# Second experts with weights split once and kept on chip, and first weights loaded ahead of the first experts

## The diff under test

The second experts get a stage of their own: 28 tiles of 128 rows. The weights of all four experts are loaded and split in the second router's stage, in 16 chunks of 128x1024 through a ring of four buffers, by ScalarE (high), VectorE and GpSimd (low, even and odd chunks), and stay on chip. TensorE reads a tile's place in them from a table into a register, and the matmuls' right operands are addressed by it. Tokens are now on the partitions in both products, so the hidden layer is 512 columns wide, its bias is a row spread over the partitions, and the gelu's result is transposed on TensorE before it is split. The first experts keep their form; their first two weights are loaded in the first route, where ScalarE and GpSimd split the first. The fold of the second attention's weights moves ahead of the first route's matmuls.

```diff
-ROWS1, SUB1 = 128, 3
-TILE1 = ROWS1 * SUB1
+TILE1 = 128
 TILES1 = (2 * S * B + E1 * (TILE1 - 1)) // TILE1
+FULL1 = -(-S * B // TILE1)
+W1 = DC * FFN
+WALL = W1 + FC * D
+PIECE = WALL // FC
+CHUNK = 1024
+CHUNKS = E1 * WALL // CHUNK
 RH = 2 * D
-SUBTILES = max(E0 * SUB0, TILES1 * SUB1)
+SUBTILES = max(E0 * SUB0, TILES1)
...
+def f0_piece(k):
+    at = [0, 2, 1, 3, 4, 5, 6, 7][k]
+    return slice(at * PIECE, (at + 1) * PIECE)
...
+            raw, w_hi, w_lo = keep.f0_raw, keep.f0_hi, keep.f0_lo
...
+            if not second:
+                for k in range(FC):
+                    c = f0_piece(k)
+                    pool.wait_ge(a_hi, k + 1)
+                    pool.tensor_tensor(w_lo[:, 0, c], raw[:, 0, c], w_hi[:, 0, c].bitcast(F32),
+                                       ALU.subtract).then_inc(g_lo, 1)
...
+                link(dve.tensor_scalar(keep.tile_base[A], te[A], float(E1 - 1), float(WALL), ALU.min, ALU.mult))
...
+                for k in range(2):
+                    sp.dma_start(raw[:, k, :], io.w_f0[k]).then_inc(ld_f[k], 16)
+                sp.wait_ge(ld_f[1], 16)
...
+                act.wait_ge(ld_f[0], 16)
+                for k in range(FC):
+                    act.copy(w_hi[:, 0, f0_piece(k)], raw[:, 0, f0_piece(k)]).then_inc(a_hi, 1)
...
             pe.wait_ge(g_ones, 1)
+            if not second:
+                pe.wait_ge(ld_w, 32)
+                for c in range(DC):
+                    for o in range(DC):
+                        mm = pe.matmul(ps_A[c][:, 0:D], wqk[:, o, c * P:(c + 1) * P], wqk[:, o, D:2 * D],
+                                       start=(o == 0), stop=(o == DC - 1))
+                mm.then_inc(folded, 1)
...
-            if not second:
-                pe.wait_ge(ld_w, 32)
-                for c in range(DC):
-                    for o in range(DC):
-                        mm = pe.matmul(ps_A[c][:, 0:D], wqk[:, o, c * P:(c + 1) * P], wqk[:, o, D:2 * D],
-                                       start=(o == 0), stop=(o == DC - 1))
-                mm.then_inc(folded, 1)
...
-def expert_tiles(nc, io, keep, second):
-    name = "f1" if second else "f0"
+def first_experts(nc, io, keep):
...
-                sp.dma_start(raw[:, b.u, :], weights[expert(b)]).then_inc(ld_w[b.u], 16)
-            def biases(b):
-                sp.wait_ge(a_g, upto(b, TWO_BEFORE))
-                sp.wait_ge(d_y, reuse(b.s))
-                e = expert(b)
-                sp.dma_start(b1[:, b.u, :], io.be1[e]).then_inc(ld_b[b.u], 16)
-                sp.dma_start(b2[:, b.u, :], io.be2[e].to_broadcast([P, D])).then_inc(ld_b[b.u], 16)
+                sp.dma_start(raw[:, b.u, :], io.w_f0[b.s]).then_inc(ld_w[b.u], 16)
+            def load_later(b):
+                if b.looped or b.s >= 2:
+                    load_w(b)
...
+            for x in ld_w:
+                sp.sem_inc(x, 16)
+            pipeline(sp, [(load_later, 2), (store, -1)], TILES)
...
-            pool.sem_inc(g_w, 2 * FC)
+            pool.sem_inc(g_w, 3 * FC)
...
-            act.wait_ge(ld_w[0], 16)
-            for k in range(FC):
-                act.copy(w_hi[:, 0, piece(k)], raw[:, 0, piece(k)]).then_inc(a_w, 1)
+            act.sem_inc(a_w, 3 * FC)
...
-            for k in range(FC):
-                dve.wait_ge(a_w, upto(Batch(0), k))
-                dve.tensor_tensor(w_lo[:, 0, piece(k)], raw[:, 0, piece(k)], w_hi[:, 0, piece(k)].bitcast(F32),
-                                  ALU.subtract).then_inc(d_w, 1)
...
+def second_experts(nc, io, keep):
+    with ExitStack() as ctx:
+        sb = lambda n, shape, dt=F32: ctx.enter_context(nc.sbuf_tensor(f"f1_{n}", shape, dt))
+        own = ctx.enter_context(semaphores(nc))
+        sem = lambda n: own(f"f1_{n}")
+        psum = lambda n: ctx.enter_context(nc.psum_tensor(f"f1_{n}", [P, 512], F32))
+        R = TILE1
+        HALF = FFN // 2
+        w_hi, w_lo = keep.w_hi, keep.w_lo
+        xs = sb("xs", [P, 2, D])
+        x_hi, x_lo = sb("x_hi", [P, 2, D], F32R), sb("x_lo", [P, 2, D], F32R)
+        u = sb("u", [P, 2, HALF])
+        g = sb("g", [P, 2, HALF])
+        h_hi, h_lo = sb("h_hi", [P, 2, FFN], F32R), sb("h_lo", [P, 2, FFN], F32R)
+        ys = sb("ys", [P, 2, D])
+        b1, b2 = sb("b1", [P, 2, FFN]), sb("b2", [P, 2, D])
+        ps_x = psum("ps_x")
+        ps_h = [psum("ps_h0"), psum("ps_h1")]
+        ps_t = [psum("ps_t0"), psum("ps_t1")]
+        ps_y = [psum("ps_y0"), psum("ps_y1")]
+        passed = sem("passed")
+        ld_x, ld_b1, ld_b2, st_y = (
+            [sem(f"{n}{k}") for k in range(2)] for n in ("ld_x", "ld_b1_", "ld_b2_", "st_y"))
+        s_xT, s_y, d_xh, d_x, d_y = whole_sems = [sem(n) for n in ("xT_ps", "y_ps", "x_hi_r", "x_r", "ys_r")]
+        s_h, s_hT, d_u, d_h, a_g, a_h = half_sems = [
+            sem(n) for n in ("h_ps", "hT_ps", "u_r", "h_r", "gelu", "h_hi_r")]
+        block = ctx.enter_context(nc.Block())
+        def half(b, k):
+            return 2 * b.s + k + 1 + 2 * CREDIT
+        LAST = -1
+        @block.sync
+        def _(sp):
+            for x in st_y:
+                sp.sem_inc(x, 16)
+            def expert(b):
+                carry(sp, passed)
+                at = bass.ds(b.s, 1) if b.looped else slice(b.s, b.s + 1)
+                return sp.value_load(keep.tile_expert[0:1, at], min_val=0, max_val=E1 - 1)
+            def hidden_bias(b):
+                sp.wait_ge(d_u, half(b, LAST - 2))
+                sp.dma_start(b1[:, b.u, :], io.be1[expert(b)].to_broadcast([P, FFN])).then_inc(ld_b1[b.u], 16)
+            def output_bias(b):
+                sp.wait_ge(d_y, reuse(b.s))
+                sp.dma_start(b2[:, b.u, :], io.be2[expert(b)].to_broadcast([P, D])).then_inc(ld_b2[b.u], 16)
+            def store(b):
+                sp.wait_ge(d_y, done(b.s))
+                sp.dma_start(keep.outs1.rearrange("(t r) d -> t r d", r=R)[b.s],
+                             ys[:, b.u, :]).then_inc(st_y[b.u], 16)
+            pipeline(sp, [(hidden_bias, 3), (store, 0), (output_bias, 2)], TILES1)
+            for x in st_y:
+                sp.wait_ge(x, 16 * (TILES1 // 2) + 16)
+        @block.gpsimd
+        def _(pool):
+            for t in range(TILES1):
+                if t >= 2:
+                    pool.wait_ge(s_xT, reuse(t))
+                pool.indirect_dma_start(
+                    xs[:, t % 2, :], None, keep.tokens1,
+                    bass.IndirectOffsetOnAxis(ap=keep.source[:, t:t + 1], axis=0),
+                    bounds_check=keep.tokens1.shape[0] - 1, oob_is_err=True).then_inc(ld_x[t % 2], 16)
+        @block.scalar
+        def _(act):
+            for x in (a_g, a_h):
+                act.sem_inc(x, 2 * CREDIT)
+            def gelu(k):
+                def stage(b):
+                    act.wait_ge(d_u, half(b, k))
+                    act.wait_ge(s_hT, half(b, k - 2))
+                    act.activation(g[:, k, :], u[:, k, :], ACT.Gelu).then_inc(a_g, 1)
+                return stage
+            def high(k):
+                def stage(b):
+                    act.wait_ge(s_hT, half(b, k))
+                    act.wait_ge(s_y, reuse(b.s))
+                    act.copy(h_hi[:, b.u, k * HALF:(k + 1) * HALF], ps_t[k][:, :]).then_inc(a_h, 1)
+                return stage
+            pipeline(act, [(gelu(0), 1), (gelu(1), 1), (high(0), 1), (high(1), 1)], TILES1)
+        @block.vector
+        def _(dve):
+            for x in (d_xh, d_x, d_y):
+                dve.sem_inc(x, CREDIT)
+            for x in (d_u, d_h):
+                dve.sem_inc(x, 2 * CREDIT)
+            def bias(k):
+                def stage(b):
+                    if k == 0:
+                        dve.wait_ge(ld_b1[b.u], b.loaded)
+                    dve.wait_ge(s_h, half(b, k))
+                    dve.wait_ge(a_g, half(b, k - 2))
+                    dve.tensor_tensor(u[:, k, :], ps_h[k][:, :], b1[:, b.u, k * HALF:(k + 1) * HALF],
+                                      ALU.add).then_inc(d_u, 1)
+                return stage
+            def split_x(b):
+                dve.wait_ge(s_xT, done(b.s))
+                dve.wait_ge(s_h, half(b, LAST - 2))
+                dve.tensor_copy(x_hi[:, b.u, :], ps_x[:, 0:D]).then_inc(d_xh, 1)
+                dve.wait_ge(d_xh, done(b.s))
+                dve.tensor_tensor(x_lo[:, b.u, :], ps_x[:, 0:D], x_hi[:, b.u, :].bitcast(F32),
+                                  ALU.subtract).then_inc(d_x, 1)
+            def low(k):
+                def stage(b):
+                    dve.wait_ge(a_h, half(b, k))
+                    at = slice(k * HALF, (k + 1) * HALF)
+                    dve.tensor_tensor(h_lo[:, b.u, at], ps_t[k][:, :], h_hi[:, b.u, at].bitcast(F32),
+                                      ALU.subtract).then_inc(d_h, 1)
+                return stage
+            def out(b):
+                dve.wait_ge(s_y, done(b.s))
+                dve.wait_ge(ld_b2[b.u], b.loaded)
+                dve.wait_ge(st_y[b.u], b.loaded)
```

(150 more changed lines are left out.)

38 lines of the change are left out of this document (10 added, 28 removed).

## What the kernel has to compute

```python
rh = gelu(x @ rW1 + rb1)
probs = softmax(rh @ rW2 + rb2)
weights, indices = top_k(probs, 2)
for e in range(4):
    xi = x * token_mask[..., e:e + 1]
    h = gelu(xi @ We1[e] + be1[e])
    out = out + (h @ We2[e] + be2[e]) * combine_w[..., e:e + 1]
```

## Where the time went without the edit

| what | value |
|---|---|
| median of 3 runs | 1024.63 us (1023.85 to 1024.71) |
| profiled execution, its own time | 1022.08 us |
| its span | 1020.0 us |
| TensorE busy | 787.8 us (77%) |
| VectorE, ScalarE, GpSimd busy | 609.6, 371.7, 518.6 us |
| first experts, first to last hidden matmul starts | 334.6 to 516.1 us |
| second router on TensorE | 654.8 to 691.5 us |
| second route's last matmuls on TensorE | 707.9 us, lasting 8.16 us |
| second experts, first hidden to last output matmul starts | 737.7 to 964.3 us |
| cast of 128x512 weights on ScalarE | 614 ns |
| gelu of 128x500 on ScalarE | 589 ns |
| low part of 128x512 weights on GpSimd | 1520 ns |
| HBM read, written | 91.47 MB, 14.55 MB |

### Profiler output for the unedited kernel

One profiled execution on the slowest core, in us unless ns is written; L12 is line 12 of the kernel. 1 busy time (PEld: TensorE's weight loads), 2 busy tenths in 40 slices (PEclk: granted clock), 3 DMA queues, 4 the chain that ended last, 5 costly groups with the idle time before them and its releaser, 6 DMA issues. The chain is left out here.

```text
span 1020.0 us, 17769 instructions
## 1 busy us (share of the span) xinstructions
PE 787.8 (77%) x5092; PEld 663.4 (65%) x5092; DVE 609.6 (60%) x1522; ACT 371.7 (36%) x905; POOL 518.6 (51%) x579
## 2 busy tenths in 40 slices
PE   5899985698742899999945889793299999999700
PEld 4678874235531799999943667472199999999700
DVE  0699992595681468566614666207366876877523
ACT  1355552243302444444302334230155546545200
POOL 4244423253504678776415775000368777776176
PEclk9599996556755899999987999795599999999955
DMA  6233323300117234441025676100635354352033
GB/s 182 73 106 105 98 66 33 17 0 21 40 36 241 68 124 133 142 167 52 31 81 148 168 205 191 31 1 1 215 134 194 118 186 169 118 193 65 31 95 98
DMA packets 68119, 106.57 MB, mean 104 GB/s; under 512 B 23821, under 2 KB 55982, under 8 KB 65518
## 3 DMA queue, kind: packets, MB, share of 16 engines
q1 hardware_dynamic: 56538, 89.03, 27.9%
q0 software_dynamic: 9920, 15.43, 6.6%
q10 hardware_dynamic: 1620, 1.64, 0.6%
HBM read 91.47 MB, written 14.55 MB: 104 GB/s over the span
## 5 line engine op out<-in xcount | busy, mean ns | idle before, releaser
L1175 POOL TENSOR_TENSOR f_w_lo<-f_raw,f_w_hi 128x512 fp32r<-128x512 f32 x144 | 217.4, 1520 | 79.1 <-ACT f_w_hi L1204 78.9
L1259 DVE CAST f_h_hi<-f_g 128x384 fp32r<-128x384 f32 (+1 forms) x160 | 95.4, 596 | 120.5 <-ACT f_g L1225 120.1
L1331 PE MATMUL f_ps_y<-f_w_hi,f_h_hi 128*128 128x256 f32 (+1 forms) x544 | 153.7, 283 | 4.5 <-DVE f_h_lo L1261 4.5
L1331 PE MATMUL f_ps_y<-f_w_lo,f_h_hi 128*128 128x256 f32 (+1 forms) x544 | 153.1, 281 | 0.0
L1331 PE MATMUL f_ps_y<-f_w_hi,f_h_lo 128*128 128x256 f32 (+1 forms) x544 | 152.9, 281 | 0.0
L1261 DVE TENSOR_TENSOR f_h_lo<-f_g,f_h_hi 128x384 fp32r<-128x384 f32 (+1 forms) x160 | 127.3, 796 | 5.5
L1313 PE MATMUL f_ps_h<-f_x_hi,f_w_hi 128*128 128x384 f32 (+1 forms) x320 | 118.8, 371 | 14.4 <-DVE f_x_lo L1252 13.4
L1159 POOL DMA_INDIRECT f_xs<-tokens,source x68 | 84.4, 1241 | 87.5 <-issue 43.1
L1313 PE MATMUL f_ps_h<-f_x_lo,f_w_hi 128*128 128x384 f32 (+1 forms) x320 | 115.4, 361 | 0.0
L1313 PE MATMUL f_ps_h<-f_x_hi,f_w_lo 128*128 128x384 f32 (+1 forms) x320 | 115.4, 361 | 0.0
L1331 PEld LDWEIGHTS f_ps_y<-f_w_hi,f_h_hi 128*128 128x128 f32 (+1 forms) x544 | 101.6, 187 | 10.3 <-POOL f_w_lo L1175 4.5
(11 more groups left out here) (239 smaller groups left out, 1553.8 us busy)
## 6 DMA issues: line engine op xcount, KB each, us to landing
f_raw<-in_w_f SPq DMA_DIRECT2D x20, 2048.0 KB, 9.2
ctxT<-in_ctxT SPq DMA_DIRECT2D x16, 361.0 KB, 3.1
e_ctxT<-in_ctxT SPq DMA_DIRECT2D x16, 361.0 KB, 4.5
outs<-f_ys SPq DMA_DIRECT2D x12, 384.0 KB
ctxN<-in_ctx SPq DMA_DIRECT2D x16, 256.0 KB, 2.7
e_ctxN<-in_ctx SPq DMA_DIRECT2D x16, 256.0 KB
outs<-f_ys SPq DMA_DIRECT2D x8, 500.0 KB
e_mask<-in_mask SPq DMA_DIRECT2D x16, 180.5 KB, 4.5
```

The costliest lines, as they stand in the source:

```text
L1175: pool.tensor_tensor(w_lo[:, b.u, c], raw[:, b.u, c], w_hi[:, b.u, c].bitcast(F32), ALU.subtract).then_inc(g_w, 1)
L1259: dve.tensor_copy(h_hi[:, f % RING, :], g[:, f % 2, :]).then_inc(d_hh, 1)
L1331: mm = pe.matmul(ps_y[b.u][0:R, m * D:(m + 1) * D], l, r, start=(f == 0 and k == 0 and m % 2 == 0), stop=(f == FC - 1 and k == 2), skip_gr ...
```

## On the chip

Faster: a run takes 4.6% less time than it did.

The changed kernel takes 977.0 us (975.15 to 979.49, 4 runs) against 1024.24 us: ratio 0.954, 95% interval 0.9515 to 0.9565. It is 47 us faster; 33 us had been forecast. In the two profiled executions the span falls by 43.6 us, from 1020.0 to 976.4 us.

What follows compares the result with a forecast made beforehand. The prediction took TensorE to set the time of both expert stages once they run, each preceded by a wait. Its terms, -14 - 13 - 10 + 4 = -33 us, gave about 991 us, range 966 to 1016.

Steps and rivals of the forecast that it cites:

- The second experts' matmuls: Body of the second expert stage: 28 tiles of 128 rows take 217 us with allowances, against 227 us; 10 us gained.
- The allowance: Second experts' body: 0.5 us a tile for two register reads on TensorE and for addresses in registers.
- The transposes: Second experts' body: ten in each tile of 128 rows at 0.136 us, 1.4 us a tile.
- The matmuls themselves: Second experts' body: 12 at 512 columns and 24 at 256 a tile, 2.8 + 2.9 us.
- The second experts' start: From the end of routing to the first hidden matmul: 21.6 us, about 8 needed without weights there; 14 us go.
- The first experts' start: Start of 29 us, weights taken out but one 2 MB load still issued there: 13 us off, earlier fold included.
- The second router: Loading and splitting 16 chunks of 512 KB beside 36.7 us of TensorE work should add about 4 us.

## Afterwards

### Why the direction and the range were right, and two terms wrong

**Main cause.** The gain comes from computing fewer padded rows in the second experts: 28 tiles of 128 rows are 3,584, where 12 of 384 were 4,608. With 36 of the new tiles, 4,608 rows again, the kernel took 1031.0 us against 1023.6 us of the kernel before in the same session, and so all of the gain was gone. The 34 us by which the stage's matmuls shortened (226.9 to 192.8 us) come out of three measured parts: eight tiles less at 6.7 us, -53.9 us; the pauses of the old form, -13.6 us (226.9 to 213.3 us when its tiles neither loaded nor split weights); and the new form at 4,608 rows against the old one without pauses, 246.7 against 213.3 us, +33.4 us, of which the eight transposes of the gelu's result, 0.79 us in each of 36 tiles, are 28 us. By the numbers of the old kernel run with 128-row tiles, two things together let the tile be small; no run took them apart. One is that the weights are kept: splitting them for each of 28 tiles kept GpSimd busy for 277 us there. The other is the turned form, with 12 hidden matmuls of 512 columns instead of 48 of 128: at 0.11 us each at full clock, the old form's 28 tiles would take about 235 us of matmuls without a wait, an estimate. That run took 1258.7 us, with its second experts at a granted clock of 0.59; what of it is the splitting and what the clock was not separated.

**The second experts' matmuls: right mechanism, wrong size.** The prediction does not speak of rows, but it priced 28 tiles of 128 rows from the distances between matmuls and so had the smaller number in it. It put a tile at 7.1 us, added 0.5 us for register reads and computed addresses, and saw 10 us gained. A tile took 6.72 us, the addresses included, and 34 us were gained. The allowance was not needed: each address cost 46 and 32 ns on the queue, and the output matmuls kept their distance of 0.12 us. The transposes were priced at 0.136 us, TensorE's busy time divided by their count. In the kernel before they came six at a time:

```profile
767.25 0.82 PE L1293 MATMUL f_ps_x<-consts,f_xs 128*128 128x128 f32 x6
767.83 0.42 PE L1313 MATMUL f_ps_h<-f_x_hi,f_w_hi 128*128 128x384 f32 x1
```

They are busy for 0.82 us, but the next matmul starts 0.58 us after the first of them, while the last is still in flight: 0.10 us each. In the changed kernel eight in a row took 0.79 us. These two terms make up 14 and about 12 us of the 24 us by which the stage undercut the forecast. The matmuls themselves took 2.84 + 2.96 us against 2.8 + 2.9 priced, 0.1 us a tile more, which takes 3 us back.

**The second experts' start: right in sum, part of the reason not named.** 14 us were to be saved by taking the weight loads from beside the gather and the weight split from ahead of the split of x; 21.6 us fell to 8.8, so 12.8. From the first transpose to the first hidden matmul it was 7.55 us and is 1.75 us, so 5.8 us stand where the weight split was. From the end of the first tile's gather issues to the transposes it was 8.1 us and is 3.9 us. The other 2.6 us the prediction did not name: the first tile is one gather now, where it was three. A smaller first tile also makes the gather's transfer and the split of x smaller, and no run took that apart from the loads; with one load beside the gather instead of two, the old kernel's start stayed at 21.5 us.

**The first experts' start: wrong.** The prediction took 13 us off because the first weights are loaded and split during the route. The first hidden matmul came 0.3 us earlier. GpSimd's eight subtractions fell onto VectorE's chain of small operations on 100x32 elements; these went from 0.18 to 1.19 us each, near the 1.25 us of one subtraction, and cost 7.6 us. The fold of the second attention's weights, moved ahead of the route's matmuls, waits for its weights and costs 2.9 us there; behind the route 3.6 us are saved. The gather then took 10.0 us from its first issue to the transposes instead of 17.4. With the route starting 0.2 us later, the sum, 0.2 + 7.6 + 2.9 - 3.6 - 7.4, is the measured -0.3. With the subtraction moved to VectorE behind the route the chain was back at 0.18 us, but the kernel took 976.7 us, since the gathered rows now waited beside the next 2 MB load. With that load held back as well it took 970.1 us; with the load held back alone, 977.5 us. From an early operation of the route (on r_diff) to the first hidden matmul it was 46.7 us in the kernel before, 46.3 in the changed one, and 38.8 with both put right: 8 of the 13 us were there, behind two limits in a row.

The Trainium skill, "SBUF — State Buffer", section "Who interferes with whom", states that a VectorE instruction with two inputs in SBUF, or in a two-port mode, and a GpSimd instruction that reads SBUF exclude each other for a whole instruction, and that a tensor_reduce never contends. The trace agrees: during the subtractions a reduce kept its 0.29 us, and an operation with two inputs went from 0.19 to 1.18 us. Which mode the held-up operations with one input ran in, no run here shows.

**The second router: right direction, too small.** 4 us were forecast for loading and splitting 16 chunks beside it; the router and the route took 5.6 us more, all of it in the router (38.2 to 43.9 us on TensorE; the 36.7 us that the prediction names leave out the first two matmuls). ScalarE's waits for chunks in it (total us, times, longest us):

```profile
ACT w_hi L1893 <- DMA f_raw<-in_w_f: 8.3, 6, 3.8
```

The casts that wait stand ahead of the gelus in its queue. TensorE's granted clock was 0.77 of full speed over these 43.9 us, where it had been 0.86. No run took these two apart.

**The rest.** The stretch from the first experts to the second router was 0.6 us shorter and the finish 1.4 us; no run tells why, and it may be the spread between executions.

The terms that were missed have opposite signs: 24 us too little gain in the matmuls and 13 us too much in the first start. That they partly cancel, so that 991 us came within 14 us of the measured time, is luck.

### What to carry to other kernels

A fixed cost for each tile (here loading and splitting weights) asks for large tiles, and large tiles are paid for in padded rows. Take the fixed cost out first, choose a form whose matmuls stay wide with a small tile, then count rows. Price the new form by the distance between instruction starts in a steady stretch, not by busy time over count: for the transposes that was 0.136 instead of 0.10 us. Work moved into a stage that "has idle engines" has to be checked against the engine that leads there: GpSimd's elementwise work beside VectorE's short operations stretched each of them sixfold (0.18 to 1.19 us). And a stage's start can have several limits of nearly the same length, so that removing one shows nothing.

### What the runs showed of the hardware that was not expected

- A VectorE operation on 100x32 elements took 1.19 us instead of 0.18 while GpSimd subtracted pieces of 128x512 at 1.25 us each.
- With the first subtraction moved to VectorE, four indirect gathers of 125 rows landed 10.0 us after their last issue beside a 2 MB load, and 3.0 us after it with that load held back.
- TensorE multiplied from register addresses at an unchanged distance of 0.12 us, with 46 and 32 ns of register work for an address.
- In the old form with 128-row tiles the granted clock averaged 0.59, though TensorE was busy for 413 of 460 us.
- At full clock a matmul of 128 columns cost 0.11 us and one of 384 columns 0.18 us: a third of the columns at 0.6 of the price.
